# Attention over eight images: the last chunk's row of maxima and the last sigmoid, keys and values product change places

### Which function is being tuned?

```python
x = x.reshape(B, C, H//2, 2, W//2, 2).mean(axis=(3, 5))      # B = 8, C = 64, N = 4096 tokens
tg = tok(x.mean(axis=(2, 3), keepdims=True) * x)
q, k = tg @ Wq.T + bq, tg @ Wk.T + bk
xK = sigmoid(q) * k + tg                                     # keys
xQ = tok(ph)              # queries: 5-tap convolutions both ways, gelu, 1x1 products
xV = tok(x) @ Wo.T + bo                                      # values
attn = softmax(einsum('bqc,bkc->bqk', xQ, xK) * C ** -0.5)
z = (attn @ xV) @ Wp.T + bp + xV
zn = layernorm(z) * gn + bn_
return upsample(zn)       # then in_proj, conv, scan over 16 states, out_proj, layernorm, silu, + x
```

### Which lines change?

In the seven preparations with a chunk behind them, `shift` on ScalarE moves from behind the eighth step to just ahead of its sigmoid; a table of functions for the exponentials is loaded right behind that sigmoid, and moves with it. `shift_row` on VectorE moves from behind the eighth step to just ahead of its keys. On TensorE the eighth values product goes from ahead of `max_rows` to behind the eighth queries product, and its bias on VectorE from step seven to the end, in all eight preparations. The start of chunk 7 waits for seven of the eight key steps; the wait for the eighth moves to the second pair of score blocks, which writes the banks that it reads.

```diff
 # DVE
-            def keys_values(b, p, behind):
+            def keys_values(b, p, behind, par):
...
+                    if ch == NQ - 1 and behind is not None:
+                        shift_row(behind, par)
                     dve.wait_ge(sig_done, g + 1)
...
-                    if ch < NQ - 1:
+                    if ch < NQ - 2:
                         bias_values(ch + 1)
...
+                bias_values(NQ - 1)
...
                 if deferred:
-                    keys_values(b + 1, 1 - p, g + 1)
-                if not last:
+                    keys_values(b + 1, 1 - p, g + 1, (j + 1) % 2)
+                elif not last:
                     shift_row(g + 1, (j + 1) % 2)
 # ACT
-            def keys_queries(b, p):
+            def keys_queries(b, p, behind, par):
...
                     act.wait_ge(kb_done, g - 1) if ch > 0 else act.wait_ge(kb_done, g)
+                    if ch == NQ - 1 and behind is not None:
+                        shift(behind, par)
                     act.activation(sg[ch % 2][:, :], st[2 * (ch % 2)][:, :], ACT.Sigmoid, bias=w("bq"))\
...
                     outputs(g)
-                    keys_queries(b + 1, 1 - p)
-                    shift(g + 1, (j + 1) % 2)
+                    keys_queries(b + 1, 1 - p, g + 1, (j + 1) % 2)
 # PE
-                    if ch < NQ - 1:
+                    if ch == NQ - 1:
+                        own_values(ch)
+                    if ch < NQ - 2:
                         own_values(ch + 1)
...
                 if fresh:
-                    pe.wait_ge(kb_done, (b + 1) * NQ + NQ)
+                    pe.wait_ge(kb_done, (b + 1) * NQ + NQ - 1)
...
                         pe.wait_ge(exp_done, g * KT + 4 * u)
+                    if fresh and u == 0:
+                        pe.wait_ge(kb_done, (b + 1) * NQ + NQ)
                     pe.sem_inc(pe_passed, 1)
                     scores(2 * u + 1)
```

More of the change, by code:

```diff
@@ L544, in _ @@
                     across(ch, k)
-            keys_values(0, 0, None)
+            keys_values(0, 0, None, None)
             for t in range(24, 32):
@@ L652, in _ @@
                     scaled(0, ch, half)
-            keys_queries(0, 0)
+            keys_queries(0, 0, None, None)
             round_keys(0, 0, NQ - 1)
```

### Where does the old version spend its time?

One profiled execution on the slowest core, in us unless ns is written; L12 is line 12 of the kernel. 1 busy time (PEld: TensorE's weight loads), 2 busy tenths in 40 slices (PEclk: granted clock), 3 DMA queues, 4 the chain that ended last, 5 costly groups with the idle time before them and its releaser, 6 DMA issues.

```text
span 11293.7 us, 162217 instructions
## 1 busy us (share of the span) xinstructions
PE 10443.9 (92%) x35555; PEld 3854.4 (34%) x35816; DVE 9586.9 (85%) x12534; ACT 7753.8 (69%) x12782; POOL 8018.2 (71%) x6496
## 2 busy tenths in 40 slices
PE   5999999999999899999999999999999999999998
PEld 2333333333333333333333333333333333333333
DVE  6555555555555799999999999999999999999999
ACT  2434444344343688888888888888888888888888
POOL 6143141340400699999999999999999999999999
PEclk9999999999999999999999999999999999999999
DMA  2011011010100344444444444444444444444444
GB/s 64 11 26 33 3 33 33 3 33 11 26 3 3 137 186 176 177 186 172 181 185 171 184 181 173 185 178 176 186 174 179 186 171 182 182 171 185 179 174 186
DMA packets 408766, 1435.32 MB, mean 127 GB/s; under 512 B 180387, under 2 KB 180515, under 8 KB 268199
## 3 DMA queue, kind: packets, MB, share of 16 engines
q1 hardware_dynamic: 408486, 1431.85, 34.0%
HBM read 1380.04 MB, written 51.62 MB: 127 GB/s over the span
## 4 chain that ended last, share of the span: by engine, by line
DVE 25%; issue 24%; PE 8%; ACT 5%; POOL 3%; DVEq 2%; POOLq 0%; ACTq 0%; DMA 0%; SPq 0%
DVE bbank L1198 12%; DVE h L1219 10%; POOL e L1095 3%; PE vbank L1402 2%; PE vbank L1401 2%; PE ybank L1453 2%; DVE qn L1188 2%; ACT L1276 1%; ACT sz L1273 1%; PE ubank L1405 1%; PE bbank L1443 1%; ACT da L1343 1%; ACT so L1311 1%; DVE dl L1177 1%; DVE yb L1184 1%
## 5 line engine op out<-in xcount | busy, mean ns | idle before, releaser
L1129 POOL TENSOR_TENSOR pr<-h,cc 128x512 f32<-128x512 f32 x4109 | 5154.4, 1270 | 543.0 <-DVE h L1219 542.2
L1219 DVE TENSOR_TENSOR_SCAN h<-da,h,bbank 128x512 f32<-128x512 f32 x3596 | 4502.1, 1263 | 0.0
L1453 PE MATMUL ybank<-pr,m_small 128*128 128x512 f32 x8212 | 4141.7, 595 | 0.6 <-POOL pr L1129 0.6
L1343 ACT ACTIVATE da<-dl,a 128x512 f32<-128x512 f32 x3599 | 2445.5, 713 | 148.6 <-DVE dl L1177 138.6
L368 DVE TENSOR_REDUCE mpart<-s 128x1 f32<-128x512 f32 x2048 | 1344.7, 685 | 1364.3 <-PE s L688 1357.7
L1198 DVE TENSOR_TENSOR bbank<-bbank,du 128x512 f32<-128x512 f32 x3597 | 2421.2, 673 | 4.4 <-POOL du L1099 2.4
L638 ACT ACTIVATE prob<-st 128x512 f32<-128x512 f32 x2048 | 1102.4, 595 | 1889.4 <-PE st L820 1855.9
L1443 PE MATMUL bbank<-bcs,selb 96*128 96x512 bf16 x3598 | 1387.4, 386 | 473.9 <-DVE h L1219 467.3
L1453 PEld LDWEIGHTS ybank<-pr,m_small 128*128 128x128 f32 x8212 | 1519.5, 191 | 830.0 <-POOL pr L1129 378.1
L297 POOL TENSOR_TENSOR qm<-qf,qh 128x512 bf16<-128x512 f32 x56 | 64.9, 1159 | 2044.4 <-ACT qh L613 2044.3
L1443 PEld LDWEIGHTS bbank<-bcs,selb 96*128 96x128 bf16 x3598 | 345.4, 96 | 2191.8 <-DVE h L1219 1790.0
(11 more groups left out here) (164 smaller groups left out, 12470.9 us busy)
## 6 DMA issues: line engine op xcount, KB each, us to landing
cc<-c_rows SPq DMA_DIRECT2D x1032, 1024.0 KB, 8.1
cc<-c_rows SPq DMA_DIRECT2D x258, 512.0 KB, 11.5
upw<-up SPq DMA_DIRECT2D x260, 256.0 KB, 10.3
xin<-x SPq DMA_DIRECT2D x128, 512.0 KB, 6.6
out<-ot SPq DMA_DIRECT2D x256, 128.0 KB, 2.3
zw<-zn_tokens SPq DMA_DIRECT2D x780, 32.0 KB, 10.5
c_rows<-crows SPq DMA_DIRECT2D x258, 36.0 KB
zn_tokens<-znb SPq DMA_DIRECT2D x64, 128.0 KB, 2.0
```

Of the source, the lines that this page charges most:

```text
L1129: pool.tensor_tensor(pr[:, n % 8, :], h[:, n, :], cc[par][:, n, :], ALU.mult).then_inc(prod_done, 1)
L1219: dve.tensor_tensor_scan(h[:, n, :], decay, inp, h[:, n, TB - 1:TB], ALU.mult, ALU.add).then_inc(scan_done, 1)
L1343: act.activation(to, dl[par][:, :], ACT.Exp, scale=a[:, n:n + 1]).then_inc(da_done, 1)
L1453: pe.matmul(ybank[:, :], w("ident"), pr[:, n % 8, :], start=False, stop=(n == S - 1))\
```

### How fast was the old version?

| | |
|---|---|
| median of 3 runs | 11294.72 us (11294.07 to 11296.56) |
| the profiled execution's own time | 11295.56 us |
| span of its profile | 11293.7 us |
| busy: TensorE (PE), VectorE (DVE), ScalarE (ACT), GpSimd (POOL) | 92%, 85%, 69%, 71% |
| mean granted TensorE clock | 0.995 of full |
| last preparation's last sigmoid starts | 3271.03 us |
| last scores of the attention start | 3719.2 us |

### What happened to the run time?

The changed kernel takes 11247.30 us (median of 6 runs, 11244.35 to 11248.67); the kernel before took 11296.42 us beside it (6 runs, 11294.07 to 11300.39). The profiled execution took 11247.08 us, with a span of 11245.2 us and a mean granted clock of 0.998 in place of 0.995.

A forecast was written before the change was run, and what follows sets the result against it. Where the change acts, a chain of dependences was taken to bound the kernel, with TensorE waiting for the row of maxima. Idle time 3.8 us plus clock 0.7 us, seven times, made 31 us: 11263 us, range 11255 to 11276.

The forecast's parts named there:

- The idle time: TensorE's wait for the row of maxima at a preparation's end: 4.28 us would shrink to some 0.4, gaining 3.8 us.
- The clock: Behind TensorE's long gap the granted clock was 0.65 over 4 us; without the gap that loss should mostly go, 0.7 us.
- I take 0.7 us: The size set for the second gain, from the granted clock behind the gap, with TensorE busy for 3.78 us of 4.
- Together 4.5 us, seven times: Sum of TensorE's idle-time and clock gains at the seven preparations the change reaches: 31 us.
- The way to the other side: Eighth keys behind shift_row delay second scores, a later table load delays exponentials: about 0.7 us a time net loss, 11300 us.

### Why was the prediction wrong?

The direction was right, the size was not: 31 us were forecast and 49 us measured. The main cause of the measured gain is that TensorE stands idle for 0.5 us, and no longer for 4.3 us, at the end of each of the seven preparations of a next image, together with the low clock that this idle time brought. Over the span the idle time in front of the scores was 32.1 us and is 5.7 us. (These seven places are called seams here; behind each starts chunk 7, the last 512 queries of the image at hand.) With GpSimd's work cut from both kernels, these two alone made 41 us. The prediction failed in two terms of its sum: the clock was priced too low, and what the earlier start of chunk 7 does to VectorE and GpSimd was not in the sum at all.

- **The idle time, forecast at 3.8 us a seam: right.** The interval that holds the preparation shrank from 83.4 to 79.6 us in each of the seven, 26.3 us in all. With the eighth values product put back in its old place (and GpSimd's work cut), 1.0 us a seam was lost again, so both that move and the earlier place of the row's work on ScalarE and VectorE count.
- **The clock, forecast at 0.7 us a seam: mis-sized.** The step "I take 0.7 us" was read from the last seam alone, where the mean granted clock over 4 us was 0.65 with TensorE busy for 3.78 us. Already there it was too small, and the prediction gave no reason for it: 3.78 us of work at 0.65 of full clock would take 1.3 us less at full clock (an estimate from that row), and in this very seam the first half of chunk 7 came 1.3 us sooner. Besides, three of the seven seams stayed at the low level for about 6.7 us where the last one did for 3.4 us, and gained 2.3 to 2.6 us. Over the seven seams the first half of chunk 7 came 12.9 us sooner, and not 4.9. That the idle time was the cause is shown: in the kernel before without GpSimd's work, 17 useless products put into the idle time kept the granted clock at 1.00, and with the row of maxima as late as ever the kernel gained 14.3 us.
- **"Together 4.5 us, seven times": a term was missing.** The sum of idle time and clock stopped at the first scores of chunk 7 and took the rest of it as unchanged. But moving chunk 7 earlier also moved VectorE's layer norm against GpSimd's pooling, which is paced by the loads of x. In the kernel before, the norm's four centring operations took 3.2 to 3.9 us in five of the seven chunks 7, where they take 0.97 us undisturbed; in the changed kernel they took 0.97 us in all seven. In the traces the second half of chunk 7 came 12.3 us sooner over the seven. With GpSimd's work cut, the kernel before itself gained 25.7 us, about half of it in chunk 7, and every centring in chunk 7 took 0.97 to 0.98 us; with the centring put one block of maxima later in the changed kernel, three of the seven were slow again and the kernel lost 16 us. So this part is a matter of phase and was luck: the change hit upon it and did not remove the collision (in the changed kernel the two operations behind the centring still took up to 2.5 and 2.4 us). Between the kernels without GpSimd's work the difference was 41 and not 49 us, so about 8 us of the gain hang on GpSimd's work in the end. That is less than 12.3 us in part because the kernel before without that work lost 16.0 us to the clock, and not 12.9.
- **The way to the other side, forecast as eighth keys that hold up the second pair of scores, and exponentials behind a later table load: not seen.** In the last seam of the changed kernel, VectorE has read the banks by 3228.8 us, and the second pair of scores starts in them at 3229.3 us with no wait. The first exponentials start at 3230.2 us, 0.7 us behind their scores, because ScalarE still rounds queries; TensorE did not wait for them.

What stays open is the 3 us by which the changed kernel's trace is longer outside of the seams. Of these, 1.7 us lie in the state-space layer, which the change does not touch and whose length differs by up to 5.7 us between the traces of this case (7572.6 to 7578.3 us), so they may be chance.

The Trainium skill (GPSIMD Engine Reference, section 1, Specifications) says that GpSimd's SBUF interfaces are shared with VectorE, with contention for VectorE instructions in a 2-port performance mode or with two SBUF inputs. The traces agree with its second case: in the kernel before, the product and the addition of two tiles in SBUF that follow the centring (lines 421 and 426) reach 2505 and 2552 ns against medians of 415 and 426 ns. An operation with one of its inputs in PSUM (line 392, median 276 ns) and one with a single SBUF input (line 399) also run beside GpSimd, and do not go above 286 and 219 ns. Whether the centring (line 413) is of the first case, no run here shows; it reaches 2487 ns against a median of 303.

### What carries over to other kernels?

When an engine waits at a seam, first order its own work so that the wait is covered: put what starts the long chain through other engines first and the work that nothing waits for behind it. Price the clock from every seam in the trace and not from one, since the same idle time left low stretches of different lengths. And when a change shifts a stage by one or two microseconds, look at which operations of VectorE will now meet GpSimd's: a sum over one engine's timeline misses it, and such a gain can go with the next reordering.

### What did the runs show of the hardware?

- An idle time of TensorE of 4.3 us was followed by the lower clock level in all seven seams of the kernel before, one of 1.5 us, left with the values product in its old place, in none; with the 17 products in the gap, whose rest was 0.61 us, in none. A third or more of such a gap's price thus lies behind it: 26 us of idle time, and 13 to 16 us lost to the low clock.
- A VectorE operation on tiles in SBUF that met a running addition of GpSimd ended only just behind it. In the third seam of the kernel before, the product of line 421 (median 0.4 us) started 0.14 us behind an addition of 2.35 us, took 2.48 us and ended 0.27 us after it; in the changed kernel it started later beside such an addition, took 0.80 us and ended 0.28 us after it. In the kernel with the centring one block later, several such meetings in a row made TensorE wait 3.19 us for maxima in the third seam, and the granted clock fell behind that too (0.57 over 4 us), as it did behind the two other waits of 3.2 us in that kernel:

```profile
1494.00:1498.00 4.00, 4.00 (x13) 0.69 (x10) 0.87 (x2) 0.00 (x0) 1.34 (x2) 0.57 0.95 209
```
